# Constant products on TensorE in the waits of a four-layer spectral network

## What was changed

A new helper multiplies constants, 128 by 128 with 128 by 512, into a bank that nobody reads at that time. It is called in the group norms (once after the mean product; in the first three norms also once after the variance product and once after the root), in the softmax (three times once the exponential's input is there, twice once the exponential is taken) and ahead of layer 2 (three times once the first piece of tiles is computed, three times once it is stored).

```diff
+        def busy(products, bk):
+
+            for _ in range(products):
+                nc.tensor.matmul(bank[bk][:, :], cst(C_STK, 128), cst(0, 512), start=True, stop=True)
+
...
-        def whole_round(eng, who, C):
+        def whole_round(eng, who, C, k=0):
             if who == "dve":
                 dve_var_in(eng, C); dve_rstd(eng, C)
             elif who == "pe":
-                pe_mean(eng, C); pe_var(eng, C)
+                pe_mean(eng, C)
+                busy(1, 3)
+                pe_var(eng, C)
+                if k < 3:
+                    busy(1, 3)
+                    eng.wait_ge(S["std_ready"], rounds["var"])
+                    busy(1, 3)
             else:
                 act_std(eng, C)
...
+                pe.wait_ge(S["xb_ready"], 4 * (L + 1))
+                pe.wait_ge(S["exp_in"], L + 1)
+                busy(3, 3)
+                pe.wait_ge(S["exp_ready"], L + 1)
+                busy(2, 3)
                 pe.wait_ge(S["mixT_in"], L + 1)
...
             whole_round(pe, "pe", 32)
             pe.wait_ge(S["mats_loaded"], 16 * 161)
+            pe.wait_ge(S["xp2_raw"], 1)
+            busy(3, 5)
+            pe.wait_ge(S["xp2_stored"], 48)
+            busy(3, 5)
 
             up(0)
...
-            whole_round(pe, "pe", 32)
+            whole_round(pe, "pe", 32, 3)
```

## The computation

```python
k = _fno_layer(xa_n, wK, wKs, bKs, (H // 2, W // 2))
q = _fno_layer(xa_n, wQ, wQs, bQs, (H // 2, W // 2))
v = _fno_layer(xa_n, wV, wVs, bVs, (H, W))
...
scores = jnp.einsum('bhtd,bhsd->bhts', qs, ks) / (np.sqrt(ks.shape[-1]).astype(np.float32) * TEMPERATURE)
attn_w = jax.nn.softmax(scores, axis=-1)
out = jnp.einsum('bhts,bhsd->bhtd', attn_w, vs)
...
projd = _fno_layer(out, wP, wPs, bPs, (H, W))
attention = _inorm(projd + xa, norm_g[1], norm_b[1])
```

## Where the time went without the edit

| What | Value |
|---|---|
| median of the runs | 862.21 us |
| the profiled execution, its own time | 864.29 us |
| its span on core 5, the slowest | 862.5 us |
| TensorE busy (share of the span) | 667.3 us (77%) |
| VectorE busy | 564.2 us (65%) |
| chain that ended last, TensorE / VectorE | 58% / 20% |
| mean granted TensorE clock, core 5 | 0.865 |
| clock at 10 to 30 us (first norm) | 1.00 |
| clock at 92 to 96 us, 96 to 100 us (first softmax) | 0.56, 0.50 |
| clock at 310 to 330 us (second norm) | 0.50 |
| clock at 340 to 345 us, 345 to 350 us | 0.67, 0.50 |
| clock at 596 to 638 us (third norm, first tiles) | 0.50 |
| clock at 742 to 754 us (fourth norm) | 0.50 |

### Its profile

The page is one execution under the profiler, slowest core; times in us unless marked ns, Lnnn a source line. Parts: engine busy times, 40 slices in busy tenths (PEclk is TensorE's granted clock), DMA queues, the critical chain, the costliest instruction groups (busy, mean ns, idle before and its releaser), DMA issues.

```text
span 862.5 us, 20131 instructions; the slowest of 8 cores (849.5 to 862.5 us)
## 1 busy us (share of the span) xinstructions
PE 667.3 (77%) x8068; PEld 498.4 (58%) x8068; DVE 564.2 (65%) x1583; ACT 247.0 (29%) x601; POOL 333.3 (39%) x486
## 2 busy tenths in 40 slices
PE   0598499989998617857999998984057999388896
PEld 0573466679887516627666888873022333267794
DVE  3867578856658969785899475697752332744452
ACT  0312112223566533120222235755102221151110
POOL 3647258844634575360888156346000000100000
PEclk9998699989889557898999898975568999699999
DMA  8662201120000005621111590000099990078501
GB/s 212 170 75 59 64 23 46 51 91 1 2 2 2 0 0 126 92 68 35 40 49 41 118 183 4 4 4 2 24 210 197 175 182 2 0 143 159 109 11 33
DMA packets 113966, 60.58 MB, mean 70 GB/s; under 512 B 60934, under 2 KB 104561, under 8 KB 113745
## 3 DMA queue, kind: packets, MB, share of 16 engines
q1 hardware_dynamic: 113874, 59.30, 33.6%
HBM read 47.59 MB, written 8.72 MB: 65 GB/s over the span
## 4 chain that ended last, share of the span: by engine, by line
PE 58%; DVE 20%; ACT 6%; POOL 5%; SPq 4%; DMA 3%; issue 3%; DVEq 0%; ACTq 0%
PE bank L1140 6%; PE bank L1107 5%; PE bank L1210 4%; PE bank L1329 3%; PE bank L1347 3%; PE bank L1085 3%; PE bank L1119 3%; PE bank L1252 3%; PE bank L1314 2%; PE bank L1169 2%; DVE low_columns L395 2%; PE bank L1272 2%; PE bank L1267 2%; PE bank L1178 2%; PE bank L1067 2%
## 5 line engine op out<-in xcount | busy, mean ns | idle before, releaser
L767 POOL TENSOR_TENSOR columns<-columns 128x128 f32<-128x128 f32 (+1 forms) x264 | 118.8, 451 | 67.8 <-DVE columns L1506 65.5
L1506 DVE TENSOR_TENSOR columns<-bank,columns 128x384 f32<-128x384 f32 (+1 forms) x264 | 124.4, 544 | 14.7 <-PE bank L1107 14.6
L660 POOL TENSOR_TENSOR columns<-columns 128x132 f32<-128x132 f32 (+4 forms) x70 | 51.9, 742 | 121.9 <-DVE columns L1556 94.0
L779 POOL TENSOR_TENSOR low_columns<-low_columns 128x8 f32<-128x8 f32 (+1 forms) x32 | 64.0, 2004 | 14.9 <-DVE low_columns L368 13.1
L339 PE MATMUL bank<-low_columns 128*128 128x8 f32 (+2 forms) x72 | 15.1, 330 | 68.0 <-DVE low_columns L395 54.5
L1107 PE MATMUL bank<-columns,low_columns 96*128 96x384 bf16 (+1 forms) x264 | 61.8, 332 | 6.0 <-DVE columns L1506 1.8
L1140 PE MATMUL bank<-columns 128*32 128x128 f32 (+1 forms) x1584 | 57.2, 278 | 1.2 <-POOL columns L767 1.2
L922 ACT ACTIVATE columns<-bank,low_columns 128x128 f32<-128x128 f32 x128 | 48.0, 455 | 26.2 <-PE bank L1223 18.2
L816 POOL MEMSET columns<- 128x4160 f32 x1 | 3.6, 3564 | 132.8 <-DVE low_columns L1732 132.8
L339 PEld LDWEIGHTS bank<-low_columns 128*128 128x128 f32 x72 | 13.5, 264 | 70.1 <-DVE low_columns L395 36.3
L1252 PE MATMUL bank<-x_tiles,columns 128*128 128x512 f32 x64 | 34.9, 695 | 23.2 <-DMA x_tiles<-scratch_x 23.2
(11 more groups left out here) (214 smaller groups left out, 1491.3 us busy)
## 6 DMA issues: line engine op xcount, KB each, us to landing
x_tiles<-scratch_x SPq DMA_DIRECT2D x32, 268.0 KB, 6.9
columns<-in_w3r SPq DMA_DIRECT2D x14, 520.0 KB, 10.2
columns<-in_w3i SPq DMA_DIRECT2D x14, 520.0 KB, 11.5
columns<-scratch_xb SPq DMA_DIRECT2D x32, 192.0 KB
scratch_xn<-columns SPq DMA_DIRECT2D x8, 512.0 KB, 3.5
columns<-scratch_xn SPq DMA_DIRECT2D x8, 512.0 KB, 10.7
x_tiles<-scratch_x SPq DMA_DIRECT2D x32, 67.0 KB, 5.8
low_columns<-in_x SPq DMA_DIRECT2D x4, 512.0 KB, 7.6
```

What stands on the lines that cost most here:

```text
L660: link(nc.gpsimd.tensor_tensor(o, a, b_, op), gp, "pool")
L767: nc.gpsimd.tensor_tensor(form(1), form(0), form(1), add).then_inc(S["comb_ready"], 1)
L779: nc.gpsimd.tensor_tensor(r, r, at(ROOT, [[0, n]]), ALU.pow).then_inc(S["rstd_ready"], 1)
L1506: v.tensor_tensor(sb[:, o:o + n], bank[(0, 1, 2, 7)[c % 4]][:, 0:n], sb[:, x:x + n], mult).then_inc(S["bx_ready"], 1)
```

## A guess before measuring

TensorE mostly waits where the change acts, for VectorE and ScalarE, so a faster clock buys little: 1.4 (norms) + 1.8 (softmax) - 0.8 (gains) = about +2 us on 862.2, predicted 864.0 us, range 858 to 869.

## Timing with the edit

Slower: a run takes 0.79% more time than it did.

The changed kernel took 870.40 us (median of 4 runs, 869.28 to 871.71); its ratio to the kernel before is 1.0079, 95% interval 1.0052 to 1.0107, so it is about 7 us slower. (The ratio leaves disturbed runs of the kernel before out.) The profiled execution took 870.32 us, with a span of 868.5 us on core 0, the slowest.

What follows compares the result with a forecast made beforehand.

Steps and rivals of the forecast that it cites:

- a late softmax: Softmax of two layers: five fillers may end about 1.8 us late in each; half taken, 1.8 us cost in all.
- a moved clock only as a gain further on: 340 to 350 us stretch and first products of layers 2 and 3 faster if warmth lasts: about 8 us, 854 us.
- Its case of a falling clock: Softmax: clock falls despite the fillers and returns some 5 us later, so they end about 1.8 us late.
- its 1.8 us of lateness: Softmax, each of two layers: how late the five fillers end if the clock falls; half was taken.
- its prices: Each filler product: about 0.86 us at full clock, about 1.71 us at half.
- Filler between mean and variance: Third and fourth norm: a 1.71 us filler delays the variance product about 0.7 us, twice: 1.4 us; first two norms: fits.
- The large ones: Skip products after the softmax gain nothing; layer 2's first tiles would gain about 3 us, swallowed by a DMA wait.
- the gain swallowed by a DMA wait: Layer 2's first tiles: about 3 us gained, then lost in TensorE's 5.30 us wait for tiles until 657.90.
- The 0.5 us put on the first products behind the fourth norm: First products after the last norm: a faster clock gains 0.5 us.
- the 0.3 us put on the mixing product in the two softmaxes: Two small softmax products: a faster clock gains 0.3 us.

## Review

### Why the prediction was wrong

It said 864.0 us, 858 to 869, the sum being 2 us more; it was 870.40 us. It had the direction, but less than a third of the size (about 2 us against about 7). Filler here means the constant products that the change puts into TensorE's waits; stage times are medians over the eight cores of one execution of each kernel.

**The main cause.** In layer 1's softmax the five constant products end about 1.4 us after the input of the mixing product, the first product behind the softmax, is ready (392.0 against 390.6 us), and the work behind them starts 0.9 us late. From there on the stretches in which the clock is granted at half lie elsewhere and last longer: the broadcast stage (the products between the skip products behind the softmax and the layer's last transforms) takes 76.2 us instead of 75.4, and the last stage of layer 1 (those transforms) takes 110.3 us on seven of eight cores, with 37.0 us of it at half clock, where it took 105.5 on four and 109 on four, with 27 and 33.8 us at half. The same 0.9 us of delay, put into the kernel before by two small VectorE operations and without any constant product, made it 4.6 us slower; leaving out the two products that end late, and keeping the other three, took about 4 us of the change's loss away and brought the last stage to 105.5 us on all eight cores. Over four kernels with this lateness and four without it, the last stage took 109.5 and 106.5 us in the mean of 32 cores each.

**The step that failed: a delay was priced at its own length.** The prediction took a late softmax as its lateness and nothing more (half of 1.8 us in each of two layers). What was missing is the wake of the delay: 0.8 us in the broadcast stage and, by the medians over the cores, 3.1 us in the last stage. The prediction thought of a moved clock only as a gain further on. The trace had what was needed to doubt that: the eight cores of the kernel before, with the same work, spent 105.5 or 109 us in that stage, and the difference was one low stretch of 6.9 us in its middle.

The lateness itself came to 0.9 us in one layer instead of 0.9 in each of two, and that the 0.9 fits is luck. Layer 0 was not late at all (19.2 us from the exponential to the broadcast products, 19.4 before), since there ScalarE's cast of 1.64 us stands between the filler's start and the exponential. The prediction read this wait, 6.3 us from the filler's start to the mixing product, in the first softmax alone; in the second it is 5.0 us. Its case of a falling clock did occur there, on all eight cores, with 3.4 us at half. And its 1.8 us of lateness does not follow from its prices: at 0.86 us for a product at full clock and 1.71 at half, five products that start at 92.29 us and have half clock for 5 us end near 99.1, about 0.5 us late. 1.8 us is the work that is left when the clock comes back.

The Trainium skill, "TensorE: Matmul & The Clock Gate", section "What's actually happening", says that the clock gate goes by how busy the engine has been recently and that the same kernel can come out differently from run to run, by the gate's phase. Here the same work differs from core to core of one execution (105.5 or 109 us for one stage); whether the phase is the reason, no run here shows. The same section puts the cost of the warm-up ramp under 1% of a typical kernel. What is seen here is not one ramp: TensorE is at half clock for at least 27% of the span (mean granted clock 0.865 before), in many stretches, and where the last stage has one of 10.2 us in its middle it takes 4.8 us longer than where it has none (110.3 against 105.5).

**Filler between mean and variance.** In each group norm one constant product stands between the product for the mean and that for the variance. It was priced at 0.7 us in each of the third and fourth norm, nothing in the first two; measured 0.5 us in the first, the third and the fourth, 1.5 us together instead of 1.4, so that the sum fits by luck. In the fourth norm the filler made the variance product start 0.7 us later (2.72 us behind the mean product instead of 2.02), and the product itself then took 0.90 us instead of 1.06. In the first norm it did not fit either. The profile's value there, a clock of 1.00, misled: no core of the two kernels has a clock record before 24 us, and the filler took 2.05 us in its two records as in the second norm at clock 0.50. In the kernel before, the first 16 records of products behind the norm took 3.78 us after the first norm as after the second. So the first norm ran at half clock too. The second norm has VectorE slower (0.8 us for one small operation), and there it fitted.

**The gains.** The large ones were rightly taken as nothing: the skip products, which follow the mixing product, are as fast at half clock (11 records in 2 us at 0.50 and at 1.00), and layer 2's first tiles do not set the end. The reason for the tiles was another one, though. The prediction had them run at full clock and the gain swallowed by a DMA wait; in fact the clock had fallen again before they landed, and eight records took 6.50 us instead of 6.67. The 0.5 us put on the first products behind the fourth norm was 0.1 us (28.8 instead of 28.9 us to layer 3's weight products). Of the 0.3 us put on the mixing product in the two softmaxes, layer 0 shows 0.2 (19.2 us instead of 19.4); in layer 1 the lateness swallows it.

**A step that was not there: the instruction stream.** Layer 3's weight products took 65.1 us instead of 63.3, with nothing changed near them. With 26 tiny products ahead of layer 2, as many products as the change adds and nearly no work, the stage took 65.0 us, and TensorE's unexplained pauses lay where the changed kernel has them. With TensorE's instructions unchanged and VectorE late it took 63.8 us. So these roughly 2 us of the stage come with the number of instructions ahead and not with the filler's work or the delay. The size is less sure: the stage spread over 62.8 to 66.2 us on the cores before and over 64.0 to 66.4 with the tiny products, and the whole kernel's time with them was the same within its noise (ratio 1.0003, 0.9959 to 1.0046). The place of the first pause is certain: in every trace it is the same on all eight cores. It comes after 130 records with no product added, 109 with 10, 98 with 16, 85 with 22, and 79 or 77 with 26. More products do not mean a longer stage: it was longest, 67.7 us, with 10.

That the pauses are fetches of instructions is argued, not shown. The argument: between two pauses lie mostly 126, 127 or 254 records of products, each with its weight load, so about 254 or 508 instructions and a few waits; and the first pause moved from 260 instructions into the stage to 154 in the changed kernel, by 106, where the change adds 106 instructions (20,237 against 20,131), and by 102 with the tiny products, where 103 were added.

The Trainium skill, "Runtime: NRT & Kernel Launch", section "Instruction fetch mechanics", says that an engine's instructions are streamed in blocks of 256 and that crossing a block is mostly hidden. The spacing agrees; if these pauses are such crossings, they are not hidden in this stage, where single ones of 2.42 and 3.24 us are seen.

**What is open.** Why 0.9 us is enough to move the low stretches was not shown. The records show a path through a low stretch near the broadcast stage's start. It lasts 3.4 us on all 32 cores of the four kernels whose layer 1 is not late, and 6.8 us on 28 of the 32 cores of the four that are; 25 of these 28 have the 110.3 us in the last stage (the others 104.5, 104.5 and 106.3). On the four late cores where it lasts 3.4 us, the broadcast stage takes 75.2 us and the last stage 105.5, 105.5, 108.4 and 111.5 us. Whether a last stage gets a low stretch in its middle is thus not settled by this alone. The parts also do not add up to the kernel's time: the softmax products alone cost 6.7 us and the rest alone about 4, the whole change about 7. Part of the reason is layer 3, whose weight products took 4.4 and 3.6 us more in these two kernels and 1.8 us more in the changed one; and the time is that of the slowest of eight cores, each with its own pattern.

### What to carry to other kernels

Work that is only there to keep an engine warm must end before the engine is wanted, with room to spare at the lower clock; here two products less per softmax were worth about 4 us. Read the wait in every layer in which the work is put: it was 6.3 us in one softmax and 5.0 in the other. Price a delay on TensorE not only by its length but by the stages behind it whose length differs between cores or executions: if a stage takes few distinct times, look which of them a small shift picks. Ask of each warming product what runs faster behind it: here the skip products were as fast cold, the norms wait for VectorE, and the clock had fallen again when the tiles came. A granted clock of 1.00 ahead of the first clock record is no measurement; the length of a known product tells more.

### What the runs showed that was not expected

A delay of 0.9 us in one place made the kernel 4.6 us slower (ratio 1.0053, 1.0016 to 1.009). In layer 1's last stage the low stretches lie at the same places on most cores, to a tenth of a us from the stage's start: at 46.0 to 56.2 us on seven cores of the changed kernel, at 47.6 to 54.5 on four of the kernel before, and nowhere in the middle on the other four.

Layer 3 depends on how many instructions stand ahead of it. In the kernel with the softmax products alone one pause was about 5 us long on four cores (5.13 us was the longest of all, on one core of the kernel with the delay). TensorE's timeline of core 0, where the stage took 67.6 us:

```profile
798.88 3.25 PE L1358 MATMUL bank<-columns 128*32 128x64 f32 x102
807.20 1.14 PE L1358 MATMUL bank<-columns 128*32 128x64 f32 x28 [5.06 <-issue]
```
